# Causal attention: the value sums ahead of the last maximum of a step, in TensorE's program

### What does this kernel compute?

```python
scores = jnp.einsum('bqhd,bkhd->bhqk', q, k) * scale
causal = jnp.triu(jnp.ones((s, s), dtype=bool), k=1)
scores = jnp.where(causal[None, None], -jnp.inf, scores)
w = jax.nn.softmax(scores, axis=-1)
out = jnp.einsum('bhqk,bkhd->bqhd', w, v).reshape(b, s, E)
return out @ Wout + bout
```

### Which lines change?

Where a causal step has a maximum left after its score unit, TensorE no longer takes it straight behind the scores; the last loop of the step takes it, behind the value sums (and behind the transposition, in the step that has it). So a step with two units goes from "maximum, scores, maximum, sums" to "maximum, scores, sums, maximum", and a step with one from "scores, maximum, sums" to "scores, sums, maximum". The work, the buffers, the waits and the other engines' programs stay.

```diff
                             scores(n, hg, u)
-                        if maxima:
+                        if maxima and not causal:
                             m = maxima.pop(0)
                             max_scores(m[0], m[2], m[3])
                         if not final and i == COPY_AT - 1:
                             pe.wait_ge(s_exp, EXP_0 + SU * n + COPY_AT - 1)
                             turn_maxima(n + 1)
                         for lo, hi in ranges:
                             if j >= 0:
                                 sums(n, b, hg, j, lo, hi)
                             elif n > 0:
                                 sums(n - 1, *before(b, hg), NT - 1, lo, hi)
                         for m in maxima:
                             max_scores(m[0], m[2], m[3])
```

### What does the profiler show before the change?

One profiled execution on the slowest core, in us unless ns is written; L12 is line 12 of the kernel. 1 busy time (PEld: TensorE's weight loads), 2 busy tenths in 40 slices (PEclk: granted clock), 3 DMA queues, 4 the chain that ended last, 5 costly groups with the idle time before them and its releaser, 6 DMA issues. The chain is left out here.

```text
span 1039.9 us, 19911 instructions; the slowest of 8 cores (1028.7 to 1039.9 us)
## 1 busy us (share of the span) xinstructions
PE 885.4 (85%) x7356; PEld 383.0 (37%) x7356; DVE 741.2 (71%) x1652; ACT 641.5 (62%) x817; POOL 439.6 (42%) x467
## 2 busy tenths in 40 slices
PE   3974879999999999999988658486999999998862
PEld 1552323343333333333322335242344444442341
DVE  4745858787787878787854596749777888773187
ACT  1345748888888888888977223332566656666511
POOL 6235437676676667675656310137011112222100
PEclk9887969999999999999999867676899999999886
DMA  7488872597757364564160420431432423302011
GB/s 163 35 238 212 135 119 58 84 119 108 106 101 120 56 106 67 90 74 63 16 124 2 128 85 0 107 85 39 81 53 64 98 43 52 52 15 59 13 59 67
DMA packets 69301, 85.71 MB, mean 82 GB/s; under 512 B 22787, under 2 KB 42163, under 8 KB 68980
## 3 DMA queue, kind: packets, MB, share of 16 engines
q1 hardware_dynamic: 65044, 80.77, 42.8%
q10 hardware_dynamic: 3664, 3.41, 1.2%
q0 software_dynamic: 496, 0.26, 0.1%
HBM read 61.62 MB, written 21.77 MB: 80 GB/s over the span
## 5 line engine op out<-in xcount | busy, mean ns | idle before, releaser
L1262 POOL TENSOR_TENSOR Anear<-Agates,tabs 128x484 f32<-128x484 f32 (+2 forms) x256 | 240.7, 941 | 156.7 <-DVE Asc L1429 151.8
L1324 ACT ACTIVATE Aprob<-Asc 128x1024 f32<-128x1024 f32 x256 | 260.9, 1019 | 15.7 <-DVE Asc L1429 14.6
L1429 DVE TENSOR_TENSOR Asc<-Asc,Anear 128x484 f32<-128x484 f32 (+2 forms) x256 | 155.7, 608 | 87.1 <-PE Asc L1498 82.4
L1359 DVE TENSOR_REDUCE Cmx<-Cmp 128x1 f32<-128x512 f32 (+3 forms) x276 | 173.8, 659 | 46.9 <-PE Cmp L1581 30.3
L1324 ACT ACTIVATE Cprob<-Csc 128x1024 f32<-128x1024 f32 (+4 forms) x176 | 149.9, 871 | 87.0 <-PE Csc L1490 86.6
L1301 ACT ACTIVATE Aabove<-Amp 128x512 f32<-128x512 f32 x232 | 138.7, 598 | 69.0 <-PE Amp L1532 65.1
L1355 DVE CUSTOM_DVE_ANT_0 Aabove<-Amp,Aabove 128x512 f32<-128x512 f32 x232 | 159.5, 687 | 19.1 <-PE Amp L1549 17.5
L1618 PE MATMUL Aop<-Aprob,values 128*17 128x256 f32 x2048 | 161.0, 388 | 6.0 <-ACT Aprob L1324 5.6
L1234 POOL TENSOR_SCALAR_AFFINE_SELECT Cprob<-Cprob 128x512 f32<-128x512 f32 x64 | 40.6, 635 | 207.4 <-ACT Cprob L1324 207.3
L1508 PE MATMUL Amp<-tabsb,item 128*128 128x242 bf16 (+2 forms) x464 | 102.5, 264 | 18.9 <-POOL item L1242 14.0
L1498 PE MATMUL Asc<-AQA,AKA 99*128 99x512 bf16 (+9 forms) x440 | 98.7, 329 | 3.0 <-ACT Aprob L1324 2.8
(11 more groups left out here) (263 smaller groups left out, 1258.0 us busy)
## 6 DMA issues: line engine op xcount, KB each, us to landing
Agates<-gate SPq DMA_DIRECT2D x16, 1024.0 KB, 9.5
AQA<-q SPq DMA_DIRECT2D x35, 128.0 KB
o<-group_out SPq DMA_DIRECT2D x64, 64.0 KB, 2.1
item<-o SPq DMA_DIRECT2D x4, 1024.0 KB, 5.6
tabs<-skew SPq DMA_DIRECT2D x32, 121.0 KB, 8.2
AKA<-k SPq DMA_DIRECT2D x30, 128.0 KB
CQA<-q SPq DMA_DIRECT2D x30, 128.0 KB
q<-parts SPq DMA_DIRECT2D x4, 768.0 KB, 8.6
```

Of the source, the lines that this page charges most:

```text
L1262: pool.tensor_tensor(near[:, u % 2, 0:hi - lo], gates[:, g, lo:hi], tabs[:, hg * G + g, place], ALU.mult).then_inc(s_prod, 1)
L1324: act.activation(prob[:, j % 2, heads[0]:heads[-1] + 1, lo:], score_view(u, heads, lo), ACT.Exp).then_inc(s_exp, 1)
L1359: vec.reduce_max(mx[:, n % 2, lo // BANK, heads[0]:heads[-1] + 1, i], max_bank(n, u)[:, 0:len(heads) * (hi - lo)].rearrange("p (g c) -> p ...
L1429: vec.tensor_tensor(sc[:, u % 2, lo:hi], sc[:, u % 2, lo:hi], near[:, u % 2, 0:hi - lo], ALU.add).then_inc(s_near, 1)
```

### How long did it take before?

| what | value |
|---|---|
| three timed executions, us | 1036.5, 1037.99, 1042.62 (median 1037.99) |
| profiled execution: its own time, us | 1041.69 |
| span of its slowest core, us | 1039.9 |
| spans of all cores, us | 1028.7 to 1039.9 |
| PE busy, share of the span | 885.4 us, 85% |
| DVE busy | 741.2 us, 71% |
| ACT busy | 641.5 us, 62% |
| POOL busy | 439.6 us, 42% |
| causal maximum reductions (L1359, DVE) | 276 on `Cmp`, 173.8 us, 659 ns each |
| causal exponentials (L1324, ACT) | 176, 149.9 us, 871 ns each |

### What happened to the run time?

Slower: a run takes 0.52% more time than it did.

The change makes the kernel slower by half a percent: ratio to the kernel before 1.0052, 95% interval 1.0031 to 1.0073, which on the 1038.53 us of the kernel before in the same session is +5.4 us (+3.2 to +7.6). Medians were 1045.01 and 1038.53 us. Both include runs with a lower clock on one die, which the ratio leaves out.

The account below looks back on a forecast made before the run. The prediction took TensorE as the limit inside the causal groups, busy 57.54 of 60 us. Its terms summed as 1038 + 3.6 - 0.7 = 1041 us, range 1034 to 1050, with 0.80 chance of staying within 1%.

Parts of the forecast that it names:

- TensorE is the limit inside the groups, no work is removed: Causal groups: TensorE busy 57.54 of 60 us; the change only fills or opens gaps, at most about 9 us over 220 winnable.
- The last unit behind the sums pushes reduction, split and next bank back by 0.6 us, in six groups, +3.6 us: Last unit of group n+1, behind 0.63 us of sums: TensorE waits about 0.6 us longer in six groups, +3.6 us.
- In most steps nothing happens, because two banks hold a pair: Most causal steps: no change; a pair's two reductions of 0.69 us run while TensorE does scores and sums.
- The wait for GpSimd at a group's end is hidden by ScalarE: Group's last step: the maximum, 0.4 us, no longer fills the sums' wait; hidden behind ScalarE's copy and five exponentials.
- The first step with sums gains 0.1 us a group: First step with sums: they go ahead where a maximum waited for VectorE; about -0.1 us in 7 groups, -0.7 us.
- VectorE running dry, the strongest way to slower: VectorE can't catch up with two banks: 0.4 us in four more steps of 8 groups, +13 us, 1054 us; slower by over 1%: 0.15.

### Why was the prediction right, and where it missed?

Exponential u is here ScalarE's u-th of the 22 of a group (0 to 21), that of step u's scores; step 16 has the last maximum unit of the next group.

**The main cause.** The change delays the last maximum unit of group n+1 by 0.63 us of value sums. VectorE, idle for 0.26 us in the meantime, reduces it later, then needs 1.26 us for the six small operations that split the maxima, and only then takes up the units of group n+2. From exponential 16 to that point it took 2.22 us before and 2.89 us after the change, and TensorE, which has two banks, waits just as much longer for one of them. With the new order in this one step alone, the rest as before, seven groups took 4.8 us more (226.3 against 221.5 us); the whole change cost 6.6 us by the traces of seven groups and 5.4 us (3.2 to 7.6) by the timed ratio.

**TensorE is the limit inside the groups, no work is removed.** Right: PE was busy 57.54 of 60 us before and 56.23 of 60 us after, at full clock both times, so every new wait went into the time.

**The last unit behind the sums pushes reduction, split and next bank back by 0.6 us, in six groups, +3.6 us.** The mechanism was right and the regular size too: 0.66 us in five of the six groups. The wait of 0.34 us that the prediction read at 883.30 is the weight load's; between the matmuls there was 0.05 us (the sums end at 883.25). So TensorE barely waited before, but it had no slack either, and the delay went into the time whole. The term was too small, 3.6 for 4.9 us (five times 0.66, 1.08 and 0.56), by two things. One is GpSimd: in groups 3 and 6 an operation of the split, 0.19 us elsewhere, now falls on its clearing of later keys and takes 0.60 and 0.59 us. In group 3 this turned 0.66 into 1.08 us; the split has a pause of 0.26 us there in both kernels, which brings it up to the clearing. The other is that group 6, which has no units behind the split, was left out of the count. Its transposition, next in line for the same split, came 1.06 us later (0.66 and the 0.40 of the held operation), and with 0.50 us of slack the group lost 0.56 us; without the held operation it would have lost about 0.16 us, an estimate from these numbers. So some 0.8 of the 4.9 us come from a collision that the prediction didn't have.

**In most steps nothing happens, because two banks hold a pair.** Right for all intervals but one: the others moved by 0.03 us or less. It failed in step 7. A step was taken to have one or two units, but three steps (7, 11 and 15) have three. In step 7 the first of the two units behind the scores now comes behind 0.84 us of sums, VectorE runs dry for 0.53 us with one more unit still to reduce than before, and the interval from exponential 8 to 9 grew from 1.21 to 1.56 us in each of seven groups, 2.5 us together. Steps 11 and 15, with as many units and sums, lost nothing of this kind. By the order of the program, a unit stands ahead of the scores only in steps with two or more, and behind step 11 none of the next three steps has two. Two steps behind step 7 and behind step 15 one has. VectorE needs 1.29 us for the two delayed reductions: behind step 15 TensorE comes to that unit 1.45 us after the first of them began and finds the bank free, behind step 7 it would come after about 1.05 us (an estimate: it took the unit before at 0.77 us, and two units in a row start 0.28 us apart). This is read from the traces and wasn't tested by a run. The prediction had counted a pair's two reductions of 0.69 us against the work between them, and not gone through the steps one by one. With the new order in this step alone, seven groups took 2.8 us more than before; but in that kernel the next step's unit follows close behind the two, with a wait of 0.25 us of its own, so the 2.8 us aren't the late unit's alone.

**The wait for GpSimd at a group's end is hidden by ScalarE.** Right: the idle time of the weight load there grew from 0.23 to 0.40 us, and the interval across the group's end did not grow; it was 0.09 us shorter in six groups, because the last sums no longer stand behind a maximum unit. The prediction had no term for that shortening, 0.5 us together.

**The first step with sums gains 0.1 us a group.** Right in sign, 0.07 us. The wait of 0.19 us for VectorE went, but one of 0.17 us for ScalarE's exponential came ahead of the sums.

**The sum.** The forecast was +3 us. The terms measured are +4.9, +2.5, -0.5 and -0.5 us, about +6.4, against +6.6 us in the traces. The measured +5.4 us was inside the range, on the side forecast, because the largest term was near its size. The range was wide enough for what was missing: step 7, 2.5 us, and the collision with GpSimd, 0.8 us. That it held without them is in part luck. VectorE running dry, the strongest way to slower, did occur, but in one step a group and for 0.35 us, not in four.

**What the other runs showed.** That units stand in pairs in every step isn't the cost. With the new order in step 16 alone 4.8 of the 6.6 us were there, and of the other steps with pairs only step 7 lost time. Three units with only scores between them do cost, 0.25 us each time, which showed when single steps were put back to the old order inside the new one: with the step of the split put back, 3.7 us of the 6.6 stayed, with both costly steps put back 3.2 us. And it isn't enough to move one consumer of the split. With the split moved behind the next reduction the interval from exponential 17 to 18 fell from 2.67 to 1.89 us, but that from 18 to 19 rose from 1.56 to 2.12, and with the transposition moved a step on as well it stayed there. How much of this rise is VectorE's lateness stays open, as in both kernels GpSimd's clearing held an operation of the split for 0.40 us.

### What carries over to other kernels?

Here TensorE feeds VectorE through two banks. Work moved ahead of a feed (0.63 us) delayed VectorE by its own length (0.66 us), and the delay became TensorE's wait because VectorE was about to start something that held it for longer than the second bank lasted, a split of 1.26 us. Where nothing of the kind followed, two banks mostly hid it. So look first at the step before such a stretch and at the steps with the most feeds, not at the average step, and look what the delayed work will then run beside. A long stretch of other work belongs behind the last feed; and the order of one step can't be judged without the end of the step before it, since a seam of two orders made three feeds in a row and cost 0.25 us.

### What did the runs show of the hardware?

A small VectorE operation can be held by GpSimd. The timeline of the kernel after, core 6, group 3:

```profile
842.33 0.19 DVE L1383 TENSOR_TENSOR Cmparts<-Cmrest,Czeros 128x32 bf16<-128x32 f32 x1
842.48 0.63 POOL L1234 TENSOR_SCALAR_AFFINE_SELECT Cprob<-Cprob 128x512 f32<-128x512 f32 x1 [3.39 <-ACT Cprob L1324]
842.55 0.60 DVE L1385 TENSOR_TENSOR Cmparts<-Cmrest,Cmparts 128x32 bf16<-128x32 f32 x1
```

The operation took 0.60 us where it took 0.19 us in other groups, and ended at 843.15, just after GpSimd's (843.11). The Trainium skill, "SBUF — State Buffer", section "Who interferes with whom", says that a VectorE instruction with two SBUF inputs contends with a GpSimd instruction that reads SBUF. It also says that the order of issue decides which of two contending instructions is blocked. The trace agrees: GpSimd's had started 0.07 us earlier, and both inputs here are in SBUF. The profile counts the blocked time as busy time of VectorE.

The granted clock differed between cores of one run. In the run with the old order in step 16 put back, cores 0 and 3 over the same part of the causal groups (columns as in the window above):

```profile
728.00:760.00 32.00, 32.00 (x289) 12.90 (x288) 21.70 (x44) 17.66 (x21) 3.71 (x6) 0.78 0.28 38
```

```profile
728.00:760.00 32.00, 30.86 (x345) 13.24 (x343) 24.85 (x49) 19.46 (x25) 5.08 (x8) 1.00 0.13 24
```

At a mean of 0.78 PE was busy all of the 32 us, and seven groups took 231.5 us on core 0 against 225.0 us on core 3. From 740 to 790 us the granted clock was 0.81 on cores 0, 1, 6 and 7 and 1.00 on the other four, so it differed between cores of one die (cores 0 to 3 are one). What made it lower isn't shown. The longer spans of such cores (1048.8 us on core 0, 1034.4 us on core 3) are a likely reason for the wide intervals of the timed ratios.
